# First layer's batch boundary: exponents of four score steps placed ahead of the GELU, scores and value products placed between turns and output products

### What does this kernel compute?

```python
x = _layernorm(x + _L0_attn_ref(x, ...))   # 16 query heads, 4 key heads of 16; softmax; output product
x = _layernorm(x + _L0_ffn_ref(x, ...))    # fp8 inputs; gelu(x @ w0) * (x @ w1), then @ w_linear
# attention core
logits = einsum('btkgh,bskh->bkgts', q * scale, k)
probs = softmax(logits)                    # exponent of the scores; the sum is a column of the value product
encoded = einsum('bkgts,bskh->btkgh', probs, v)
return dot(encoded.reshape(B, T, N * H), out_kernel)
```

### Which lines change?

On ScalarE the exponents of the next batch's first four score steps go ahead of the copy `act_enc_t`, and all eight GELU operations go behind that copy, at the boundaries of the first three batches. On TensorE the scores of steps 2 to 5 and the first two value products of the next batch's first unit are issued at the boundary, among the turns and ahead of the output products, and the next unit's loop starts at its third quarter. The turn of the rounded input (`turn_x_b16`) moves one value product later, and its copy on ScalarE one exponent later. The last boundary stays as it is.

```diff
                 for s in range(PAIRSTEPS):
-                    if u or s >= 2:
+                    if s >= (4 if b and k == 0 else 0 if u else 2):
                         act_exp(u, s)
-                    if b and (k, s) == (1, 1):
+                    if b and (k, s) == (1, 2):
                         act_xt_b16(b - 1)
 ...
-                if k == KV - 1 and b == 0:
-                    act_enc_t(0)
-                elif k == KV - 1:
+                if k == KV - 1 and b < BATCH - 1:
+                    for s in range(4):
+                        act_exp(u + 1, s)
+                    act_enc_t(b)
+                if k == KV - 1 and b:
                     for m in range(FT):
                         if b == BATCH - 1 and m == FT // 2 - 1:
                             act_turn_x(0, 2)
-                        if m == FT // 2:
+                        if b == BATCH - 1 and m == FT // 2:
                             act_enc_t(b)
                         act.wait_ge(gate_up_rounded, (b - 1) * FT + (m + 1))
                         act_gelu(b - 1, m)
 ...
-                for sc in range(NCH):
+                for sc in range(2 if b and k == 0 else 0, NCH):
 ...
-                    if b and (k, sc) == (0, 3):
+                    if b and (k, sc) == (1, 0):
                         turn_x_b16(b - 1)
 ...
                 if k == KV - 1:
                     if b == BATCH - 1:
                         turn_x(0, 2)
-                    turn_enc(u)
-                    if b == 0:
-                        pe.wait_ge(consts_loaded, 4 * 16)
-                    if b == BATCH - 1:
+                        turn_enc(u)
                         first_queries_and_keys(False)
-                    turn_enc_t(b)
-                    if b == BATCH - 1:
+                        turn_enc_t(b)
                         first_queries_and_keys(True)
+                    else:
+                        scores(u + 1, 2)
+                        scores(u + 1, 3)
+                        turn_enc(u)
+                        encoded(u + 1, 0)
+                        if b == 0:
+                            pe.wait_ge(consts_loaded, 4 * 16)
+                        turn_enc_t(b)
+                        scores(u + 1, 4)
+                        encoded(u + 1, 1)
+                        scores(u + 1, 5)
                     project_out0(b)
```

### What did one profiled run look like?

The page is one execution under the profiler, slowest core; times in us unless marked ns, Lnnn a source line. Parts: engine busy times, 40 slices in busy tenths (PEclk is TensorE's granted clock), DMA queues, the critical chain, the costliest instruction groups (busy, mean ns, idle before and its releaser), DMA issues.

```text
span 1156.5 us, 23735 instructions
## 1 busy us (share of the span) xinstructions
PE 1089.3 (94%) x8776; PEld 691.9 (60%) x8776; DVE 856.2 (74%) x1764; ACT 614.7 (53%) x1872; POOL 94.4 (8%) x65
## 2 busy tenths in 40 slices
PE   6778988896999999999999999999999999999998
PEld 4523233343567677776767866666867676666665
DVE  5866477778888888688888388888478888485446
ACT  4876887976555554255555155555145555333332
POOL 2200000000230101100010001010000101000001
PEclk9888999998999999999999999999999999999999
DMA  5220002010200000000000000000002010000001
GB/s 195 86 73 33 33 1 71 12 65 1 91 2 0 0 0 2 19 2 1 0 0 19 2 1 1 0 0 19 1 1 79 0 36 1 1 19 1 36 36 37
DMA packets 7841, 28.24 MB, mean 24 GB/s; under 512 B 1632, under 2 KB 2656, under 8 KB 6880
## 3 DMA queue, kind: packets, MB, share of 16 engines
q1 hardware_dynamic: 7776, 27.35, 6.5%
HBM read 21.05 MB, written 2.10 MB: 20 GB/s over the span
## 4 chain that ended last, share of the span: by engine, by line
PE 72%; DVE 17%; issue 5%; ACT 4%; DMA 1%; POOL 0%; DVEq 0%; POOLq 0%; ACTq 0%
PE ps L1477 12%; PE ps L1462 10%; PE ps L1743 7%; PE ps L1876 6%; PE ps L1694 5%; PE ps L1887 3%; PE ps L1677 3%; DVE region_b_sb L1066 2%; PE ps L1605 2%; PE ps L1593 2%; PE ps L1652 2%; PE ps L1688 2%; PE ps L1667 2%; PE ps L1372 2%; PE ps L1414 1%
## 5 line engine op out<-in xcount | busy, mean ns | idle before, releaser
L1477 PE MATMUL ps<-region_a_sb 128*128 (+1 forms) x768 | 186.0, 379 | 1.4 <-ACT region_b_sb L545 1.4
L470 ACT ACTIVATE region_b_sb<-ps 128x1024 f32<-128x1024 f32 x128 | 123.2, 1026 | 29.6 <-PE ps L1362 29.6
L1462 PE MATMUL ps<-region_a_sb 128*128 128x512 f16 x564 | 128.0, 379 | 4.4 <-issue 2.8
L551 ACT ACTIVATE region_b_sb<-ps 128x256 f32<-128x256 f32 x128 | 51.9, 406 | 127.1 <-PE ps L1477 127.1
L1477 PEld LDWEIGHTS ps<-region_a_sb 128*128 128x128 f16 x768 | 72.3, 98 | 71.1 <-issue 4.8
L1022 DVE RECIPROCAL region_b_sb<-region_b_sb 128x512 f32<-128x512 f32 x32 | 107.3, 3353 | 1.1
L397 POOL TENSOR_TENSOR region_b_sb<-region_b_sb,half_sb 128x8 f32<-128x8 f32 x32 | 52.4, 1636 | 561.1 <-DVE region_b_sb L1027 561.1
L1462 PEld LDWEIGHTS ps<-region_a_sb 128*128 (+1 forms) x564 | 54.7, 98 | 64.4 <-issue 3.9
L576 ACT ACTIVATE region_a_sb<-ps 128x128 f32<-128x128 f32 x256 | 66.9, 284 | 43.1 <-PE ps L1694 43.1
L587 ACT ACTIVATE region_b_sb<-ps,region_b_sb 128x64 f32<-128x64 f32 x256 | 77.8, 335 | 15.7 <-DVE region_b_sb L1104 14.5
L1743 PE MATMUL ps<-w_out_sb,region_b_sb 128*128 128x256 f16 x768 | 85.8, 273 | 0.0
(11 more groups left out here) (189 smaller groups left out, 2041.8 us busy)
## 6 DMA issues: line engine op xcount, KB each, us to landing
w_out_sb<-in_w_all SPq DMA_DIRECT2D x16, 448.0 KB, 4.1
xs_sb<-x_sb SPq DMA_DIRECT2D x8, 512.0 KB, 3.2
region_b_sb<-in_w_ff SPq DMA_DIRECT2D x3, 1024.0 KB, 4.7
region_b_sb<-in_x_t SPq DMA_DIRECT2D x4, 512.0 KB, 3.8
x_sb<-in_x SPq DMA_DIRECT2D x1, 2048.0 KB, 8.0
region_b_sb<-in_w_out SPq DMA_DIRECT2D x1, 2048.0 KB, 9.4
region_a_sb<-in_w_ug SPq DMA_DIRECT2D x1, 2048.0 KB, 7.9
out_x<-x_sb SPq DMA_DIRECT2D x3, 512.0 KB, 2.6
```

What stands on the lines that cost most here:

```text
L470: nc.scalar.activation(probs[:, s % 4], ps[:, 2 * (s % 2):2 * (s % 2) + 2, :], ACT.Exp).then_inc(exp_done, 1)
L1462: last = nc.tensor.matmul(ps[:, bank, :], columns_of(w, k, p, n * 128, 128), xp[:, k, :], start=(i == 0), stop=(i == len(products) - 1))
L1477: last = nc.tensor.matmul(ps[:, c % 2, :], xp[:, k, c * TOK:(c + 1) * TOK], columns_of(w, k, p, QKS, VG), start=(i == 0), stop=(i == len(p ...
```

### What were the times without the change?

| what | value |
|---|---|
| median of 3 runs | 1158.42 us (1158.1 to 1158.98) |
| the profiled execution, its time and its span | 1158.29 us, 1156.5 us |
| TensorE (PE) matmul busy, share of the span | 94% |
| VectorE (DVE) busy | 74% |
| ScalarE (ACT) busy | 53% |
| mean granted TensorE clock | 0.983 of full |
| chain of work that ended last, by engine | PE 72%, DVE 17%, issue 5%, ACT 4% |

### What happened to the run time?

The edit hardly moved the run time (+0.23%).

| what | before | after |
|---|---|---|
| median | 1158.32 us (1154.62 to 1160.83, 20 runs) | 1161.07 us (1158.20 to 1163.53, 20 runs) |
| ratio to before | | 1.0023, 95% interval 1.0013 to 1.0033 |
| the profiled execution, its time and its span | 1158.29 us, 1156.5 us | 1162.56 us, 1160.7 us |
| mean granted TensorE clock | 0.983 | 0.981 |
| chain that ended last | PE 72%, DVE 17%, issue 5%, ACT 4% | PE 67%, DVE 18%, ACT 7%, issue 5% |

The change made the kernel 2.75 us slower. The profiled execution of after is one of its longer ones, so its stretches are read by their parts, not by its end.

What follows compares the result with a forecast made beforehand. It took a chain at each boundary, ending in the first gate and up products, as the bound, not the exponents alone. Terms: -2.0 + 0.6 = -1.4 us, giving 1157.0 us, range 1154.2 to 1160.5 us.

Steps and rivals of the forecast that it cites:

- gain of 2.0 us at the first boundary: First boundary: moved scores and value products fill TensorE's waits, so output products run at full clock; gain about 2 us.
- loss of 0.3 us at each of the next two: Second and third boundaries: first GELUs come behind the copy and a table load; slack swallows most, loss about 0.3 us each.
- late residual: Second and third boundaries: VectorE multiplies and rounds GELU results first, so the residual comes 1 to 2.5 us later.
- slack: Second and third boundaries: about 2 us between rounding and gate products, said to swallow most of the residual's delay.
- The bounding chain: Each boundary: turn, division, turn, copy, output products, residual, norm and rounding, rounded input's turn, first gate and up products.
- where 1.4 us had been put: First boundary: output products start about 1.4 us later, behind two scores and one value product.
- where 1 us had been put: First boundary: output products, at full clock, end about 1 us sooner.
- The gain behind the turn: First boundary: the rounded input's copy, no longer followed by queued exponents before the gate products, gives another 1 us.
- The fifth exponent starts where it did: Second and third boundaries: ScalarE's work is the same, its idle 2.3 us before the copy only replaced; fifth exponent unmoved.
- The sentence on the other side: Later boundaries: TensorE idles about 3 us, clock falls, each loses 2 to 3 us, giving 1161.5 us; slower had chance 0.22.

### Why was the prediction wrong?

The prediction said 1157.0 us, 1.4 us faster, from a gain of 2.0 us at the first boundary and a loss of 0.3 us at each of the next two. The kernel took 1161.07 us, 2.75 us more than before (ratio 1.0023, 1.0013 to 1.0033).

The step that failed is the loss of 0.3 us at each of the two later boundaries. It took a late residual, swallowed by slack, for the whole cost, and gave nothing to TensorE's wait for the fifth exponent, which it kept as a risk only. The main cause of the slower kernel is TensorE's clock at the second and third boundary. All eight GELU operations and two table loads now stand between the batch's copy and the fifth exponent. TensorE has used up the four exponents that were done ahead, finishes the output products and waits 3.73 us; behind that wait its clock is granted at 0.50 for about 6 us, a value product takes 1.93 us for 1.07, and the turn of the rounded input comes 2.5 us after that input is ready. With fifteen unused matmuls in each of the two waits and nothing else altered, the clock stayed at 1.00 and the time fell from 1161.07 to 1158.84 us; with eight more ahead of the first turn it fell to 1156.47 us. With the change at the first boundary alone the kernel took 1157.34 us, so the other two boundaries carry 3.7 us of loss. Of that the fillings there took back 2.2 us by the medians; the rest is about the cost of the new order at full clock, told below.

Point by point:

- The bounding chain (turns, division, copy, output products, residual, norm, turn of the rounded input, gate products) was named rightly for the old order. In the new order the chain at the second and third boundary runs through the exponents and the value products ahead of the turn.
- The first boundary, 2.0 us to be won because the moved work keeps the clock up under the output products: these did fall from 6.07 to 3.72 us, and the residual came 3.0 us earlier in the span (0.8 us of it from ahead of the boundary). Counted from batch 0's last value product, the output products started 0.1 us later, where 1.4 us had been put, and ended 2.2 us sooner, where 1 us had been put. But the prediction asked only what the clock does under the output products, and not what TensorE waits for next. With its score steps used up it waited 1.84 us for the rounded input, the clock was granted at 0.53 from 112 to 119 us, and the batch ended 0.9 us earlier, not 2.0. The gain behind the turn was there: with the clock kept up, 1.8 us from the turn to the first gate product, for 3.0 us before. The kernel with the first boundary's change alone was 0.8 us faster than before. Filling the old order's waits, with nothing moved, gave 1156.48 us: at full clock the old order's first stretch took 44.80 us and the new order's 44.21 us, for 47.60 us before, so what was to be had at this boundary was nearly all clock, and it needed no reordering.
- The fifth exponent starts where it did: right. It started 14.3 us behind the eighth (the last) gate and up product of the batch before at both boundaries, before 14.7 and 14.2 us.
- The residual 1 to 2.5 us later at these boundaries, and the loss 0.3 us each: the delay was about right (0.8 and 2.5 us), the loss was not. This is the term that failed, with 2.0 and 2.5 us measured, or 2.7 and 2.5 us against the old order at full clock (52.11 and 52.16 us; in the profiled execution of before the second stretch was 0.6 us longer, its own output products being slow). Of it 1.8 and 1.7 us are the clock, by the profile with the waits filled (52.97 and 52.96 us from gate product to gate product, 54.76 and 54.68 without). The other 0.9 and 0.8 us are not the late residual, which so far was rightly said to be swallowed: with the residual moved ahead and all waits filled, the rounded input was ready 1.7 us earlier, and yet its turn and the first gate product came no sooner, at 21.39 and 23.11 us behind the last batch's eighth gate product with and without. The turn now stands one value product, and so two exponents, further back in the order; that this is the 0.9 and 0.8 us is inferred from the rows, and was not run by itself.
- The sentence on the other side, that TensorE idles about 3 us behind the output products, that its clock falls, that each boundary loses 2 to 3 us, and that the time is 1161.5 us, told what happened (3.73 us, 0.50, 2.0 and 2.5 us, 1161.07 us). That its time came so near is partly luck, since it counted on 2.0 us won at the first boundary. It was put down as a risk though the kernel before had shown, with a granted clock of 0.60 under its first output products, what shorter waits of about 1 us can do. It should have been the likeliest case, since the wait could be counted from the GELU and table-load rows.

### What carries over to other kernels?

Moving work ahead of a wait leaves a hole where the work was: count what TensorE has left to do in the next stretch, and if it must wait there for microseconds, take half rate for the work behind that wait as a likely case. Here two waits of 3.73 us were each followed by about 6 us at half rate, and one of 1.84 us in one execution and not in another. A wait on TensorE can be filled with matmuls whose result nobody reads, which is also the cheapest test of whether a loss is the clock. Before reordering for the sake of the clock, try the filling in the old order: here it gave 1156.48 us, and the reordered kernel with its waits filled 1156.47 us. At full clock throughout, the three stretches add up to 149.1 us in the old order (44.80, 52.11, 52.16) and 150.1 us in the new one (44.21, 52.97, 52.96); so by this estimate, put together from several executions, the reordering itself costs 1 us.

### What did the runs show of the hardware?

The clock falls in some executions and not in others at a place where the order of work is the same. The old order's output products took 6.07, 5.41 and 3.72 us at its three boundaries in one execution; with the new order at the first boundary alone, they took 3.72 us at the second and 5.41 us at the third boundary. At the first boundary of the new order the clock fell in the profiled execution of the change, and stayed up in that of the run with only the later waits filled; that run's times spread over 4.6 us, and over 2.0 us once the first wait was filled too. The Trainium skill tells of such a spread from run to run for the first matmuls of a kernel ("TensorE: Matmul & The Clock Gate", "Part 1: The HAM clock gate"). Here it is seen in the middle of one. The 20 executions of the kernel before spread over 6.2 us (1154.62 to 1160.83 us), more than the 2.75 us of the change.
